# Channel sums of an image patch embedding: four additions on GpSimd instead of VectorE

## The edit

The four additions leave VectorE's program and stand in GpSimd's, after its first memsets and before its conversion of the masks. A new semaphore, `pixels_added`, counts the first two; `channel_sums` now counts the last two, so its waiters want 2. GpSimd's later clearing of the pixel buffer also waits until the high and low parts of all pixels are made.

```diff
+            for c in range(2):
+                for h in range(2):
+                    pool.wait_ge(d_x[c][h], 16)
+            nc.gpsimd.tensor_tensor(xsum[:], xin[:, 0], xin[:, 1], ALU.add).then_inc(pixels_added, 1)
+            pool.wait_ge(pixels_squared, 2)
+            nc.gpsimd.tensor_tensor(xsq[:, 0], xsq[:, 0], xsq[:, 1], ALU.add).then_inc(pixels_added, 1)
+            for h in range(2):
+                pool.wait_ge(d_x[2][h], 16)
+            pool.wait_ge(pixels_added, 2)
+            nc.gpsimd.tensor_tensor(xsum[:], xsum[:], xin[:, 2], ALU.add).then_inc(channel_sums, 1)
+            pool.wait_ge(pixels_squared, 3)
+            nc.gpsimd.tensor_tensor(xsq[:, 0], xsq[:, 0], xsq[:, 2], ALU.add).then_inc(channel_sums, 1)
             pool.wait_ge(d_cn, 16)
...
-            pool.wait_ge(channel_sums, 1)
+            pool.wait_ge(pixels_low, 2 * CH)
+            pool.wait_ge(pixels_high, 2 * CH)
+            pool.wait_ge(channel_sums, 2)
...
-            pixels = add_pixels(1, None)
             centre_w_low(1)
-            squares = mark(add_squares(1, None))
             x_low(2)
             outer_w_low(2)
             dve.wait_ge(weight_sums, 1)
             nc.vector.tensor_copy(rows[:], bank[4][:, 0:DIM]).then_inc(weight_sums_out, 1)
-            pixels = add_pixels(2, pixels)
-            add_squares(2, squares).then_inc(channel_sums, 1)
             scaled = scale_centre(2)
...
-            pe.wait_ge(channel_sums, 1)
+            pe.wait_ge(channel_sums, 2)
```

More of the change, by code:

```diff
@@ L200, in vit_tower @@
         channel_sums = sem("channel_sums")
+        pixels_added = sem("pixels_added")
         outer_low = sem("outer_low")
@@ L811, in x_low @@
                                             ALU.subtract).then_inc(pixels_low, 1)
[L813 to L830, removed]
             outer_w_low(0)
```

## What the kernel has to compute

```python
shifts = ((1, -1, 1, -1), (-1, 1, -1, 1), (-1, 1, 1, -1), (1, -1, -1, 1))
parts = [x] + [_shift2d(x, HALF * s[2], HALF * s[0]) for s in shifts]
xc = jnp.concatenate(parts, axis=1)
...
mu = patches.mean(axis=-1, keepdims=True)
var = patches.var(axis=-1, keepdims=True)
xn = (patches - mu) * jax.lax.rsqrt(var + LN_EPS) * ln_gamma + ln_beta
return jnp.einsum('bnp,dp->bnd', xn, W) + b
```

## Baseline

| | |
|---|---|
| Time, median of 3 runs | 174.55 us (172.61 to 174.96) |
| The profiled execution's own time | 172.67 us |
| Its span | 170.9 us |
| TensorE busy | 147.0 us (86%) |
| VectorE busy | 115.1 us (67%) |
| ScalarE busy | 76.4 us (45%) |
| GpSimd busy | 43.7 us (26%) |
| Mean granted TensorE clock | 0.970 |

### One profiled run, no edit

How to read it: one execution, slowest core, us unless ns; L and a number is a source line. 1 busy time by engine, 2 the same in 40 slices (tenths; PEclk the granted TensorE clock), 3 DMA queues, 4 the chain that set the end, 5 groups by cost and what they waited for, 6 DMA issues and landing times.

```text
span 170.9 us, 5533 instructions
## 1 busy us (share of the span) xinstructions
PE 147.0 (86%) x2269; PEld 124.1 (73%) x2269; DVE 115.1 (67%) x354; ACT 76.4 (45%) x205; POOL 43.7 (26%) x63
## 2 busy tenths in 40 slices
PE   7199999999998995898978697989868999897593
PEld 2069889766998894777966586887658988775491
DVE  2499999750276486869678887764889684289501
ACT  0969802100211304465563746564077774563520
POOL 8400780440260330335343404112212000100000
PEclk9969999999999999999999879999999999999969
DMA  5999910000000000000000000000000000000000
GB/s 174 355 401 435 428 40 0 0 6 0 0 4 0 0 4 0 6 0 4 0 6 0 6 4 0 0 4 4 0 4 4 4 23 5 25 11 4 23 4 30
DMA packets 3006, 8.62 MB, mean 50 GB/s; under 512 B 597, under 2 KB 1190, under 8 KB 2854
## 3 DMA queue, kind: packets, MB, share of 16 engines
q1 hardware_dynamic: 2838, 7.88, 12.0%
q10 hardware_dynamic: 144, 0.39, 0.7%
HBM read 7.82 MB, written 0.45 MB: 48 GB/s over the span
## 4 chain that ended last, share of the span: by engine, by line
PE 63%; DVE 13%; ACT 10%; issue 7%; DMA 4%; SPq 1%; POOL 0%; ACTq 0%; DVEq 0%
PE ps L1297 19%; PE ps L1716 5%; PE ps L1653 4%; DMA win<-in_tokw 4%; ACT xin L659 3%; PE ps L1379 3%; PE ps L1657 3%; PE ps L1280 2%; PE ps L1520 2%; PE ps L1699 2%; PE ps L1565 2%; PE ps L1685 2%; PE ps L1516 2%; PE ps L1616 1%; PE ps L1460 1%
## 5 line engine op out<-in xcount | busy, mean ns | idle before, releaser
L1297 PE MATMUL ps<-xh,ws 128*128 128x336 f32 (+2 forms) x144 | 29.3, 320 | 0.0
L1297 PEld LDWEIGHTS ps<-xh,ws 128*128 128x128 f32 x144 | 22.7, 193 | 2.6 <-issue 2.0
L1297 PE MATMUL ps<-xl,ws 128*128 128x336 f32 (+2 forms) x96 | 20.6, 308 | 0.0
L659 ACT ACTIVATE xin<-ps 32x384 f32<-32x384 f32 (+1 forms) x28 | 14.7, 526 | 7.8 <-PE ps L1616 7.2
L418 POOL TENSOR_TENSOR mv<-mv,cn 128x1 f32<-128x1 f32 x12 | 6.8, 568 | 39.1 <-DVE mv L926 39.1
L1297 PEld LDWEIGHTS ps<-xl,ws 128*128 128x128 f32 x96 | 15.7, 189 | 0.0
L1653 PE MATMUL ps<-xin,vs 128*32 128x128 f32 x192 | 12.9, 303 | 1.2 <-ACT xin L659 1.1
L1086 DVE TENSOR_TENSOR hid<-hid,ps 128x192 f32<-128x192 f32 (+1 forms) x12 | 4.2, 350 | 10.8 <-PE ps L1716 10.8
L1716 PE MATMUL ps<-lws,xsq 96*128 96x192 f32 (+1 forms) x48 | 10.3, 337 | 1.1 <-DVE hid L1086 0.5
L1653 PEld LDWEIGHTS ps<-xin,vs 128*32 128x32 f32 x192 | 8.3, 118 | 2.2 <-ACT xin L659 1.6
L451 POOL TENSOR_TENSOR xsq<-xin,cn 128x384 f32<-128x384 f32 x4 | 3.4, 840 | 23.9 <-ACT xin L605 23.9
(11 more groups left out here) (194 smaller groups left out, 402.2 us busy)
## 6 DMA issues: line engine op xcount, KB each, us to landing
lws<-in_lw SPq DMA_DIRECT2D x1, 2124.0 KB, 15.4
xin<-in_x SPq DMA_DIRECT2D x6, 338.0 KB, 7.2
win<-in_tokw SPq DMA_DIRECT2D x3, 576.0 KB, 8.8
win<-in_tokw SPq DMA_DIRECT2D x2, 384.0 KB, 8.7
cn<-in_con SPq DMA_DIRECT2D x1, 567.5 KB, 11.2
win<-in_tokw ACTq DMA_DIRECT2D x1, 384.0 KB, 3.4
out<-hid SPq DMA_DIRECT2D x4, 96.0 KB
out<-hid SPq DMA_DIRECT2D x2, 30.0 KB
```

The costliest lines, as they stand in the source:

```text
L659: e = nc.scalar.activation(pbd[own, 0:n, :, i, :], src[own, 0:n], ACT.Copy)
L1297: mm = pe.matmul(patches(bank[2 * ih + b0], a), stationary[part], moving(v[:, c], a, half, ih), start=opens, stop=closes, skip_group_check ...
```

## Forecast, written ahead of the run

The prediction took TensorE alone to bound the kernel from about 8.6 to 49 us, with nothing won directly. A late copy of the weight sums made it 174.55 + about 2.7 = 177.3 us, between 173.5 and 181.0 us.

## On the chip

Run time went up by 4.0%.

The changed kernel takes 181.65 us (median of 4 runs, 179.62 to 185.47) where the kernel before takes 174.75 us: a ratio of 1.040, 95% interval 1.023 to 1.057. Timed again later it had a ratio of 1.045 (1.039 to 1.051). The ratios leave disturbed executions out, the medians do not. The profiled execution has a span of 177.8 us against 170.9 us, 6.9 us more.

A forecast was written before the change was run, and what follows sets the result against it.

The forecast's parts named there:

- TensorE bounds the stretch from 8.6 to 49 us: From about 8.6 to 49 us the waits are TensorE's alone; the four additions, 6.2 us of VectorE, lie off that chain.
- An addition of 1352 elements on GpSimd takes about 3.0 us: GpSimd's moved additions: estimated at 2.1 ns an element, 3.0 us each and 12 us for the four.
- The additions will wait for gaps of VectorE: GpSimd's additions beside two-input VectorE work: they wait for VectorE's gaps, then hold VectorE for about 3 us each.
- Three of them come before the copy of the weight sums: VectorE's copy of the weight sums: late by 9.0 - 1.55 = 7.5 us, costing TensorE about 3 us.
- 4.4 us of slack: Copy of the weight sums in the kernel before: ends at 26.90 us, wanted by TensorE at 31.31 us.
- a case priced at 180 us: If each addition waits for a long gap, sums come at about 40 us and TensorE's clock falls in the wait: 180 us.
- the sum of 2.7 us: Whole kernel: about 2.7 us added to 174.55 us, giving the forecast of 177.3 us.

## Review

### Why the prediction was wrong

The main cause of the slowdown is that VectorE stands still while GpSimd adds: TensorE then waits 4.1 us for it, and its next matmuls, at a lower clock, take 3.2 us more. VectorE's low part of the pixels takes 4.50 us with an addition of 3.22 us on GpSimd beside it, and 1.62 us without. With the additions left out altogether, and the patch statistics with them, the kernel measured 0.999 of the time before (0.995 to 1.003); with write-only clearing of the same length in their place, 1.001; with the additions, 1.040 and 1.045. The Trainium skill's "SBUF — State Buffer", section "Who interferes with whom", states that a VectorE instruction with two SBUF inputs contends with a GpSimd instruction that reads SBUF, and not with one that only writes it. The traces agree on both halves: 4.50 us beside additions, 1.63 us beside clearing. No run here separates GpSimd's reading from its computing.

- **TensorE bounds the stretch from 8.6 to 49 us, and nothing is won directly by taking 6.2 us from VectorE.** Right. Without any additions the kernel takes the time of before (a ratio of 0.999).
- **An addition of 1352 elements on GpSimd takes about 3.0 us.** Right: 3.12 to 3.50 us, against 1.55 us on VectorE. The Trainium skill's "GPSIMD Engine Reference", section "Elementwise — side-by-side cycle accounting", puts an fp32 addition of 2048 elements at 1.96 times VectorE's time; the first one here, of 1352 elements and beside VectorE's work, is 3.22 / 1.55 = 2.1 times.
- **The additions will wait for gaps of VectorE and then hold it for about 3 us each.** Half right. They held it for about 2.9 us each, but did not wait for gaps: the additions of squares began 0.08 us after ScalarE's squares ended (18.71 against 18.79 us, and 29.76 against 29.84 us), in the midst of VectorE's work.
- **Three of them come before the copy of the weight sums, and VectorE makes one addition fewer ahead of it: 7.5 us late against 4.4 us of slack, about 3 us for TensorE.** The right deadline, with both counts wrong. All four additions came before the copy on GpSimd, and two, not one, had stood ahead of it in VectorE's program, as the kernel before shows (the copy follows at 26.56 us):

```profile
19.22 1.55 DVE L823 TENSOR_TENSOR xsum<-xin 128x1352 f32<-128x1352 f32 x1
...
21.64 1.55 DVE L830 TENSOR_TENSOR xsq<-xsq 128x1352 f32<-128x1352 f32 x1
```

  With the second count right, three additions would have made the copy 9.0 - 3.1 = 5.9 us late, 1.5 us beyond the slack; that the sum came nearer to the wait was luck, as the two errors point opposite ways. The copy was 9.35 us late: 11.4 us of holding, less about 3 us for VectorE's two additions, plus 0.9 us in which VectorE now waits for ScalarE. TensorE waited 3.29 us for it, after 0.77 us at channel 1, 4.1 us together.
- **TensorE's clock falls only if each addition waits for a long gap, in a case priced at 180 us; the sum of 2.7 us holds nothing for it.** This is the step that failed. In the wait of 3.29 us for the copy the clock fell, and the spreading of the weight sums and the four matmul groups after it ran at 0.62 and 0.56 of full speed: the spreading took 3.68 instead of 2.21 us and the four groups 4.63 instead of 2.93 us, 3.2 us more. The kernel before had shown the price at its start, where TensorE's idle wait for the first weights ends at a clock of 0.50: 20 small matmuls took 2.09 us there, and the next 20 of the same kind 1.07 us. Its rows of these, and of the four groups:

```profile
8.62 2.09 PE ps L1280 x20
...
16.77 1.07 PE ps L1280 x20
...
33.52 2.93 PE ps L1297 x20
```

  With TensorE's wait filled with matmuls on zeros the clock stayed at 1.00 and the two stretches took 2.45 and 2.92 us, with a copy just as late.

The sum as the traces have it, up to the patch sums: 4.1 us of waits, 3.2 us at the lower clock, and about 1 us in the matmuls before. Most of that last part does not belong to the change: the first 40 matmuls took about 0.8 us longer, and in the run without additions 1.2 us longer (7.28 against 6.06 us). TensorE began 0.2 us sooner, and the 40 matmuls behind its first wait took 0.4 us longer. That is the 8.2 us by which the patch sums are late. The kernel is still 8.2 us late at 170 us, and 6.9 us at the end, because 96 short matmuls near the end ran at a clock of 0.50 in the profile before and of 1.00 in the one after (1.91 us from 161.76 us on, against 1.20 us from 169.93 us on), and some behind them were slower too. So the spans' difference is 1.3 us less than the change cost up to there; why the clock fell near the end in one profile and not in the other is not shown. With TensorE's wait filled, the patch sums came 2.1 to 2.5 us earlier, and 1 to 2 us of it showed in the time, with intervals that overlap: the clock's share of the final time is less sure than its place in the trace.

The forecast was 2.7 us slower with an upper bound of 181.0 us, and 6.9 us was measured: the direction and the deadline held, and VectorE was held as forecast, though not after waiting for gaps; a wait of 4.1 us instead of about 3 and the 3.2 us at the lower clock made up the rest.

### What to carry to other kernels

Work moved to GpSimd is not off VectorE if it reads SBUF while VectorE has two SBUF inputs: here 13.0 us of additions held VectorE for 11.4 us to save it 6.2. Count all such work against every deadline of VectorE that follows, not only the nearest: moving just the two pixel additions cost 1.1% (0.4 to 1.9%), by a deadline at 18 us that was not on the list, that of the centre weights that VectorE hands to ScalarE. And if the wait that results leaves TensorE idle for some 3 us, price the matmuls after it at the lower clock in the likeliest case: here 3.2 us of trace behind a wait of 3.3.

### What was not expected of the hardware

In the kernel before, GpSimd's conversion of 165 mask values a partition took 6.09 us beside an unbroken run of VectorE, and the forecast took from it that GpSimd must wait for a gap. The additions did not wait, and VectorE did. With only the pixels' additions on GpSimd a conversion of 128 values took 3.98 us beside VectorE's work. But it took 0.51 us in the run without additions, where VectorE worked beside it too, on a row of two that took 1.72 instead of 1.62 us. Work that excludes each other fits both the slow conversions and the additions; why a conversion waits long at one time and not at another, and why the additions are waited for, was not tried and stays open.
